# Slot mixture of experts: maxima and sums over the slots moved from TensorE to VectorE, and the first octet reordered

### What is the reference?

```python
x = _layernorm(x, norm_g, norm_b)
se = _layernorm(slot_embeds, slot_g, slot_b) * scale
logits = jnp.einsum('bnd,esd->bnes', x, se)
dispatch = jax.nn.softmax(logits, axis=1)
combine = jax.nn.softmax(logits.reshape(x.shape[0], x.shape[1], -1), axis=-1)
slots = jnp.einsum('bnd,bnes->besd', x, dispatch)
gate = jax.nn.gelu(jnp.einsum('besd,edf->besf', slots, Wg) + bg[None, :, None, :], approximate=False)
up = jnp.einsum('besd,edf->besf', slots, Wu) + bu[None, :, None, :]
eout = jnp.einsum('besf,efo->beso', gate * up, Wd) + bd[None, :, None, :]
eout = eout.reshape(eout.shape[0], -1, eout.shape[-1])
return jnp.einsum('bns,bso->bno', combine, eout)
```

### What does the change do?

Five things change. (1) The maximum over slots: `top` is turned in blocks of 32x32 by VectorE, reduced, the four quadrants of 32 partitions are brought together by short copies and reduced, spread again by short copies, and turned back as a broadcast. (2) The sum over slots goes the same way, into a number a token. The TensorE products for both, and the ScalarE copy of the row, are gone. (3) The pieces stand between the `hidden` operations of an octet's last two chunks and of the next octet's first one; at the end of the last octet, the pieces of its sum stand between the last `expert_out` and `finish`. (4) The scores of the next octet start one chunk earlier, x_hat moves from VectorE to ScalarE, and the turned x goes to PSUM bank M instead of G[1]. (5) The opening does scores and dispatch only; its running maximum is made partly after the dispatch and partly in the first chunk, whose GpSimd and combine work comes later. Of the 32 aggregations of batch statistics at the start of the block, 24 move into the attention stage.

```diff
-    AHEAD = ((), (), (0,), (1, 2), (3,), (4, 5), (6,), (7,))
+    AHEAD = ((), (0,), (1, 2), (3,), (4, 5), (6,), (7,), ())
...
-            x_stats(c, dve, s["aggr"])
+            for t in range(PAIRS - OP, PAIRS):
+                dve.bn_aggr(c.stats[:, t, :], c.bn[:, t, :]).then_inc(s["aggr"], 1)
...
+            def by_quadrant(source, turned, n, op, count):
+                dve.transpose(turned[:], source).then_inc(s[n + "_turned"], 1)
+                need(dve, s[n + "_turned"], count)
+                dve.tensor_reduce(quad[n][:, 0, :], turned[:].rearrange("p (b i) -> p b i", i=32), AX.X, op
+                                  ).then_inc(s[n + "_quad"], 1)
+            def together(n, out, op, count):
+                need(dve, s[n + "_quad"], count)
+                for q in range(1, Q):
+                    last = dve.tensor_copy(quad[n][0:32, q, :], quad[n][32 * q:32 * (q + 1), 0, :])
+                last.then_inc(s[n + "_together"], 1)
+                need(dve, s[n + "_together"], count)
+                return dve.tensor_reduce(out, quad[n][0:32].rearrange("p q b -> p b q"), AX.X, op)
...
+            def max_spread(o):
+                need(dve, s["mtok"], o + 2)
+                for q in range(1, Q):
+                    last = dve.tensor_copy(mtok[32 * q:32 * (q + 1), :], mtok[0:32, :])
+                last.then_inc(s["max_spread"], 1)
+            def max_rows(o):
+                need(dve, s["max_spread"], o + 2)
+                dve.transpose(mb[:].rearrange("p (b i) -> p b i", i=32), over(mtok[:], 32, 2)).then_inc(s["mb_ready"], 1)
...
+            def sum_spread(o):
+                need(dve, s["dtok"], o + 1)
+                need(dve, s["x_new"], o)
+                for q in range(Q):
+                    last = dve.tensor_copy(ra[32 * q:32 * (q + 1), :],
+                                           dtok[0:32, :].rearrange("p (t q) -> p t q", q=Q)[:, :, q])
+                last.then_inc(s["den"], 1)
...
+            def first_chunk():
+                hidden(0, 0, 0, 0)
+                first_top(3)
+                hidden(0, 0, 0, 1)
+                shift_dispatch(0, 0)
+                first_top(4)
+                hidden(0, 1, 0, 0)
+                first_top(5)
+                hidden(0, 1, 0, 1)
+                first_top(6, 7)
+                slots_low(0, 0)
+                expert_out(0, 0, 0)
+                dve.wait_ge(s["first_top"], CH - 1)
+                max_quadrants(-1)
+                sum_dispatch(0, 0)
+                max_column(-1)
+                max_spread(-1)
+                max_rows(-1)
...
             walk(dve, body)
             expert_out(LAST, 1, CH - 1)
+            sum_column(OCTETS - 1)
+            sum_spread(OCTETS - 1)
+            sum_inverse(OCTETS - 1)
             finish(OCTETS - 1)
...
+                    act.activation(xh[:, p, :], c.x[:, t, :], ACT.Identity, bias=shift[:, t:t + 1], scale=c.inv[:, t:t + 1]
+                                   ).then_inc(s["x_hat"], 1)
...
-                    if ch == CH - 1 and has_head(o):
-                        need(pe, s["lb_max"], 8 * (o + 2))
-                        need(pe, s["gelu"], 4 * k + 3)
-                        for t in range(OP):
-                            last = pe.transpose(G0[:, t, :], top[:, t * P:(t + 1) * P], c.ident[:])
-                        last.then_inc(s["top_t"], 1)
-                    if ch == CH - 1 and has_core(o):
-                        need(pe, s["ct_summed"], 7 * (o + 1))
-                        need(pe, s["hidden"], 4 * k + 3)
-                        for t in range(OP):
-                            last = pe.matmul(U[0][:, t:t + 1], total[:, t, :], ones[:], start=True, stop=True)
-                        last.then_inc(s["den"], 1)
...
-                    if ch == CH - 1 and has_head(o):
-                        need(pe, s["mtok"], o + 2)
-                        need(pe, s["gelu"], 4 * k + 4)
-                        pe.wait_ge(s["ident_r"], 1)
-                        for t in range(OP):
-                            last = pe.matmul(G[1][:, t * P:(t + 1) * P], mtok[:, t:t + 1].to_broadcast([P, P]), ident_r[:],
-                                             start=True, stop=True)
-                        last.then_inc(s["mb"], 1)
```

More of the change, by code:

```diff
@@ L917, in body @@
                                       ).then_inc(s["slot_lo"], 1)
+                    dve.wait_ge(s["bn"], OP * (OCTETS - 1))
+                    for t in range(OP, PAIRS - OP):
+                        dve.bn_aggr(c.stats[:, t, :], c.bn[:, t, :]).then_inc(s["late_aggr"], 1)
                     dve.wait_ge(s["first_hi"], 1)
@@ L1220, in stage_experts0 @@
         eo = [sb(f"expert_out{i}", [P, OP, D]) for i in range(2)]
+        bcol = sb("b_cols", [P, 2, EH])
+        ones, warm = sb("ones_col", [P, 1]), sb("warm_col", [P, 1])
+        nm = sb("neg_max_d", [P, CH, OB])
+        rb = sb("dispatch_inv", [P, OB])
+        ra = sb("combine_inv", [P, OP])
+        quad = {n: sb(f"{n}_by_quadrant", [P, Q, OT // 32]) for n in ("max", "sum")}
+        dtok = sb("sum_c", [P, OT // 32])
+        mtok = sb("max_c", [P, OT // 32])
+        shift = sb("x_shift", [P, PAIRS])
         media = MediaWeights(c, lined_up(nc))
@@ L1226, in stage_experts0 @@
         M = c.bank(ctx, "psM", [P, 2, 512], 2)
-        G0 = G[0][:].rearrange("p (t s) -> p t s", t=OP)
-        G1 = G[1][:].rearrange("p (t s) -> p t s", t=OP)
+        M1 = M[:, 1, :].rearrange("p (t s) -> p t s", t=OP)
         U1 = U[1][:].rearrange("p (t s) -> p t s", t=OP)
         DOWN = (DN[:], U1)
-        names = ("bd_loaded rows_loaded ones_ready ident_r aggr inv_a inv_b inv_done b_t b_ready "
-                 "x_hat x_scaled x_normed tx lnT_hi lnT_lo lb lb_max raw top_t mtok mb mb_ready "
+        names = ("bd_loaded rows_loaded ones_ready aggr inv_a inv_b inv_done shift_done b_t b_ready "
+                 "x_hat x_scaled x_normed tx lnT_hi lnT_lo lb lb_max raw first_top max_turned max_quad max_together mtok max_spread mb_ready "
                  "shifted eb_exp eb_sum eb_inv eb_normed td d_ready sl sl_hi sl_lo ct_sub ct_ready ct_summed "
-                 "w_hi w_lo den den_inv den_gated gate up gelu hidden down eo_ready combined x_new bn")
+                 "w_hi w_lo sum_turned sum_quad sum_together dtok den den_inv den_gated gate up gelu hidden down eo_ready combined x_new bn")
         s = {n: sem("b_" + n) for n in names.split()}
@@ L1292, in sum_combine @@
                 if ch == 1:
-                    need(pool, s["den"], o)
+                    need(pool, s["sum_turned"], o)
                 else:
@@ L1303, in body @@
                     k = o * CH + ch
-                    if has_core(o):
+                    if has_core(o) and (o, ch) != (0, 0):
                         if ch == 0:
@@ L1309, in body @@
                     if ch == 0 and has_head(o) and has_core(o):
-                        need(pool, s["x_hat"], o + 1)
+                        need(pool, s["x_hat"], OP * (o + 1))
                         need(pool, s["sl"], 8 * o)
@@ L1317, in body @@
                         pool.tensor_tensor(t[:], t[:], over(nb[:], OP, 1), ALU.add).then_inc(s["x_normed"], 1)
-                    if has_core(o):
+                    if (o, ch) == (0, 0):
+                        shift_combine(o, 0)
+                        shift_combine(o, 1)
+                    elif has_core(o):
+                        if (o, ch) == (0, 1):
+                            sum_combine(o, 1)
                         if ch < CH - 1:
@@ L1362, in column_max @@
                 if n == 1:
-                    need(dve, s["top_t"], o + 1)
-                if n > 0:
+                    need(dve, s["sum_quad"], o)
+                if n > 0 and has_core(o):
                     need(dve, s["lb_max"], j)
@@ L1368, in column_max, with first_top, bias_columns @@
                                   negate=True).then_inc(s["lb_max"], 1)
+            def first_top(*chunks):
+                for n in chunks:
+                    need(dve, s["first_top"], n - 1)
+                    dve.tensor_tensor(top[:], raw[:, 0, :] if n == 1 else top[:], raw[:, n, :], ALU.max
+                                      ).then_inc(s["first_top"], 1)
+            def bias_columns():
+                dve.wait_ge(s["b_t"], 1)
+                dve.tensor_copy(bcol[:], U[1][:, 0:2 * EH]).then_inc(s["b_ready"], 1)
@@ new lines, in shift_dispatch, with sum_dispatch @@
+            def shift_dispatch(o, ch):
+                k = o * CH + ch
+                n = (ch + 3) % CH
+                need(dve, s["raw"], k + 4)
+                need(dve, s["lb_max"], k + 4)
+                need(dve, s["td"], k + 2)
+                dve.tensor_tensor(eb[(ch + 1) % 2][:], raw[:, n, :].rearrange("p (b n) -> p b n", b=OB),
+                                  over(nm[:, n, :], SEQ, 2), ALU.add).then_inc(s["shifted"], 1)
+            def sum_dispatch(o, ch):
+                k = o * CH + ch
+                need(dve, s["eb_exp"], k + 4)
```

(189 more changed lines are left out.)

42 lines of the change are left out of this document (7 added, 35 removed).

### What did one profiled run look like?

How to read it: one execution, slowest core, us unless ns; L and a number is a source line. 1 busy time by engine, 2 the same in 40 slices (tenths; PEclk the granted TensorE clock), 3 DMA queues, 4 the chain that set the end, 5 groups by cost and what they waited for, 6 DMA issues and landing times. The chain is left out here.

```text
span 1505.8 us, 33716 instructions
## 1 busy us (share of the span) xinstructions
PE 1382.6 (92%) x12029; PEld 1174.4 (78%) x12029; DVE 953.5 (63%) x2374; ACT 1011.9 (67%) x2019; POOL 523.3 (35%) x510
## 2 busy tenths in 40 slices
PE   5898699899999999999999999988999999876995
PEld 4887588787888888888888888877778888754773
DVE  6998766765766767667667666552455555644455
ACT  5887587576677676776776767647778888633552
POOL 3112355322322322323223223302235555635553
PEclk9999899999999999999999999999999999988998
DMA  8200100499980000000000000031000000022235
GB/s 235 72 1 1 58 2 1 80 171 102 44 89 2 2 1 2 2 2 2 2 2 1 2 2 2 1 86 43 1 29 13 17 16 15 30 69 62 76 99 171
DMA packets 124980, 60.46 MB, mean 40 GB/s; under 512 B 41945, under 2 KB 120241, under 8 KB 124690
## 3 DMA queue, kind: packets, MB, share of 16 engines
q1 hardware_dynamic: 120274, 48.92, 19.1%
q0 software_dynamic: 4544, 9.38, 1.9%
HBM read 28.84 MB, written 29.44 MB: 39 GB/s over the span
## 5 line engine op out<-in xcount | busy, mean ns | idle before, releaser
L1349 DVE SCALAR_TENSOR_TENSOR hidden<-psU,b_cols,gelu 128x512 f32<-128x512 f32 x256 | 191.5, 750 | 173.7 <-ACT gelu L1474 101.4
L1474 ACT ACTIVATE gelu<-psG,b_cols 128x512 f32<-128x512 f32 x256 | 176.2, 689 | 112.1 <-PE psG L142 98.8
L1296 POOL TENSOR_TENSOR combine_sum<-combine_sum,combineT 128x512 f32<-128x512 f32 x48 | 63.3, 1318 | 298.5 <-ACT combineT L1488 298.5
L1325 POOL TENSOR_TENSOR dispatchT<-dispatchT,dispatch_inv 128x512 f32<-128x512 f32 x64 | 67.7, 1057 | 232.7 <-DVE dispatch_inv L1453 232.7
L1608 PE MATMUL psU<-w_down,hidden 128*64 128x128 f32 x2048 | 123.4, 273 | 0.0
L1608 PE MATMUL psDown<-w_down,hidden 128*64 128x128 f32 x2048 | 122.7, 273 | 0.0
L1861 POOL TENSOR_TENSOR probs<-probs,row_sum 128x512 f32<-128x512 f32 x64 | 66.3, 1035 | 143.7 <-DVE row_sum L1974 142.7
L1608 PEld LDWEIGHTS psU<-w_down,hidden 128*64 128x64 f32 x2048 | 113.2, 137 | 1.3 <-issue 1.2
L1608 PEld LDWEIGHTS psDown<-w_down,hidden 128*64 128x64 f32 x2048 | 113.9, 137 | 0.1
L140 PE MATMUL psG<-slots_hi,w_gate_hi 128*128 128x512 f32 x256 | 106.0, 414 | 3.0 <-issue 1.9
L140 PE MATMUL psU<-slots_hi,w_up_hi 128*128 128x512 f32 x256 | 101.7, 397 | 5.5 <-DVE expert_out L1355 4.7
(11 more groups left out here) (406 smaller groups left out, 3624.1 us busy)
## 6 DMA issues: line engine op xcount, KB each, us to landing
sorted_x<-empty_rows SPq DMA_DIRECT2D x1, 12736.0 KB, 84.4
tile_rows<-sorted_x SPq DMA_DIRECT2D x78, 65.0 KB
sorted_x<-empty_rows SPq DMA_DIRECT2D x1, 4544.0 KB, 33.7
expert_ys<-expert_y SPq DMA_DIRECT2D x16, 256.0 KB, 3.7
x<-in_x SPq DMA_DIRECT2D x8, 256.0 KB, 5.1
ctx<-in_ctx SPq DMA_DIRECT2D x8, 256.0 KB, 5.3
w_gate_raw<-in_L_ffn_Wg SPq DMA_DIRECT2D x1, 2048.0 KB, 10.8
w_up_raw<-in_L_ffn_Wu SPq DMA_DIRECT2D x1, 2048.0 KB, 16.0
```

What stands on the lines that cost most here:

```text
L1325: pool.tensor_tensor(e[:], e[:], over(rb[:], SEQ, 2), ALU.mult).then_inc(s["eb_normed"], 1)
L1349: dve.scalar_tensor_tensor(hid[e][:, half, :], U[half][:], bcol[:, 1, 4 * ch + 2 * e + half:][:, 0:1], gel[half][:], ALU.add, ALU.mult).th ...
L1474: act.activation(gel[half][:], G[half][:], ACT.Gelu, bias=bcol[:, 0, 4 * ch + 2 * e + half:][:, 0:1]).then_inc(s["gelu"], 1)
```

### How long did it take before?

| what | before |
|---|---|
| median of 3 runs | 1509.96 us (1508.77 to 1511.51) |
| the profiled execution: its time, its span | 1507.54 us, 1505.8 us |
| TensorE matmul busy | 1382.6 us, 92% of the span |
| VectorE busy | 953.5 us, 63% |
| ScalarE busy | 1011.9 us, 67% |
| GpSimd busy | 523.3 us, 35% |
| first expert block | about 156.8 to 1002 us of the span |

### What happened to the run time?

The edit hardly moved the run time (+0.31%).

The changed kernel is slower, by a little and clearly: median 1512.83 us against 1507.72 us of the kernel before, 37 runs of each, ratio 1.0031 with a 95% interval of 1.0024 to 1.0038. The forecast was 1491 us.

The account below looks back on a forecast made before the run. TensorE's own instructions were taken to set the octet rate, if VectorE gives each `hidden` in time. 14 + 0.9 + 2 + 4 - 2.5 - 1.5 = 17 us, with shared-bank waits 19 us: 1491 us, range 1483 to 1499.

Parts of the forecast that it names:

- What is removed: TensorE work gone at seven octet boundaries, 14 us, and the last octet's sum, 0.9 us, with x_hat off VectorE, 2 us.
- three TensorE pieces a boundary: At octet boundaries: turn of `top`, product with ones and spread (0.66, 0.95, 0.66 us) go, saving about 2.0 us each time.
- moving x_hat: At octet boundaries, x_hat leaves VectorE where the first `hidden` is due: some tenths saved each time, 2 us in all.
- The last 2 us: Whole kernel: a little likely gained from waits that shared banks caused, raising the gain from 17 to 19 us.
- What the pieces cost: VectorE at boundaries: about four more passes, roughly 3 us, nearly hide in idle before `hidden`; 0.4 us each, 2.5 in all.
- The other side: VectorE's pieces delay `hidden` over 3 us at every boundary, first chunk VectorE-bound, ending at 1514 us; slower had chance 0.04.
- The opening: Start of the block: first gate product some 8 us sooner, 4 us given back in the first chunk, net gain 4.
- The tail: At the very end, some ten short operations between the last `expert_out` and `finish` cost 1.5 us.

### Why the forecast of 1491 us was wrong

**The main cause.** In this kernel short VectorE copies within SBUF, 166 ns each when GpSimd rests, were held up for as long as a GpSimd instruction ran beside them. At each octet boundary but the first the seven copies of the slot sum fell together with GpSimd's scaling of dispatch, its subtractions for combine and its x_normed, and took 3.06 and 1.98 us instead of about 0.5 and 0.65. VectorE works in a fixed order, so `hidden` came late, and TensorE waited 1.15 and 1.01 us for it. With reductions over an axis of length one in place of all short copies, at the same places and with GpSimd unchanged, the kernel took 1495.03 us, where the kernel before took 1504.93 and the changed one some 1509.6 (an estimate, 1.0031 times that). With the copies kept and only GpSimd's first subtraction of an octet made to wait for them, it took 1490.73 us (some 4.4 us of its gain lie at the boundary after octet 0, where short `tensor_scalar` pieces that both kernels have had been held up in the same way). Two opposite edits, one at each side of the overlap, both brought the boundary from 14.5 to 11.8 us. That shows the overlap, and not the number of pieces, to be the cause. The Trainium skill, "SBUF — State Buffer", section "Who interferes with whom", says that VectorE's copies and `tensor_scalar` on fp32 in SBUF can take the ports shared with GpSimd, that whoever comes first holds them for its whole instruction, and that `tensor_reduce` never contends on this chip. By that rule the copies wait and the reductions do not, and these traces agree: 1010 ns against 158 ns for the same move of 16 columns.

**What is removed: right in the sum.** The forecast put three TensorE pieces a boundary at 2.0 us, 14 us in all, 0.9 us for the last octet, and another 0.3 us a boundary, 2 us in all, for moving x_hat (the normalising of x) off VectorE. TensorE's busy time fell by 13.0 us, and once the wait was gone the boundary took 11.8 us instead of the 14.15 us of before, 2.35 us less, against 2.3 forecast for both terms. The split was off: in the kernel before the `up` product behind x_hat came 0.32 us after its neighbour instead of 0.23, so x_hat cost it 0.1 us and not 0.3. The last 2 us, added to 17 for waits at shared banks, came from no row, and no run shows them.

**What the pieces cost: this is the step that failed.** The forecast set about four passes, roughly 3 us, against an idle time of 0.67 us ahead of each `hidden`, and allowed 0.4 us a boundary, 2.5 us for all of them. Measured, against a chunk of 11.8 us, were 2.7 us at the boundary and 0.6 us in the last chunk, 3.3 us an octet, more than the 2.45 us that TensorE gave up; with the slower spacing told below (0.8 us more) and a turn of x 0.3 us shorter, an octet went from 102.3 to 103.6 us. Of the 3.3 us the reductions took away 3.1, and 0.2 us was left in the last chunk. The pieces were priced by their size, as if nothing else ran. The full passes did cost what they were priced at: 0.70 us for a turn of 128x512, 0.69 us for its reduction. The tiny copies did not, and they were not priced at all.

**The row was there to be read.** The forecast used x_hat at 0.93 us for one 128x128 piece as a saving. Four such pieces took 1.10 us together where GpSimd rested and 3.47 us where it ran `combineT`. A quarter of the columns of a 0.69 us pass at 0.93 us says that something holds the instruction up (it was 0.28 us where GpSimd rested), and the change put seven copies in just that place. There the 3.47 us of x_hat had delayed an `up` product by 0.1 us only; the copies, in two groups of 3.06 and 1.98 us, were more than the slack of VectorE.

**The other side named the right place, and its size came close by luck.** It said that the pieces would delay `hidden` by over 3 us at each boundary, with a first chunk bound by VectorE, and give 1514 us; slower had a chance of 0.04. The delay was 3.3 us an octet and the time 1512.83. But it thought of the amount of work; the reductions, which are the same amount, show that this costs 0.2 us an octet.

**The opening: near in the net.** The forecast had the first gate product 8 us sooner and 4 us given back in the first chunk, net 4. It came at 169.10 instead of 178.08 us, 9.0 sooner; 5.6 us were given back, since the `slots` product at the end of octet 0 started at 270.19 instead of 273.54, net 3.35. Some of the 9.0 is clock, for which the forecast had no term: over 162:173 of the kernel before, with TensorE busy for 4.93 us, the granted clock was 0.53, nine score products came about every 0.43 us instead of every 0.23 and a turn took 1.09 us instead of 0.66, by my estimate 2.2 us together. In the changed kernel it was 1.00 over 150:200. How much of that TensorE would have waited for anyway, no run shows.

**The tail: right.** Short pieces behind the last `expert_out` were put at 1.5 us, less the 0.9 us of TensorE's sum. From the last `slots` product to the first instruction of the next stage 21.5 us passed instead of 21.1, net 0.4 against 0.6. GpSimd was idle there, and the three copies that bring the sum together took 0.52 us.

**Not thought of: a slower spacing of the large products.** Between neighbouring gate and up products, with no wait, TensorE took 0.2326 us instead of 0.2288, 0.1 us a chunk. With the tiles of the block back at their old addresses it took 0.2296, and an octet 0.5 us less. With both that and the reductions the kernel took 1488.35 us, 0.9894 of the kernel before. So most of the forecast's gain of 19 us (1509.96 to 1491) was there, 16.6 us (1504.93 to 1488.35), behind two effects that it did not have. The held-up copies are the larger one, 14.6 us from the estimated 1509.6 to 1495.03, and without them the change would have been a gain. Which tile's address matters, and how it acts on the spacing, stays open; and since the timed difference for placement alone, ratio 1.0017 (1.0004 to 1.0030) against 1.0031 (1.0024 to 1.0038), is not clear of the noise, for the intervals overlap, its size rests on the spacing and on the two kernels with reductions: 1495.03 us with the new addresses, 1488.35 us with the old ones.

### What carries over to other kernels?

Price a VectorE copy or `tensor_scalar` within SBUF by what GpSimd does at that moment, not by its size alone: before moving small pieces into a stretch, look in the trace for one of the same kind there and compare its time with the shortest of its kind. Where GpSimd is busy, a reduction over an axis of length one moved 16 columns in 0.16 us undisturbed, and to make GpSimd wait until the short pieces were through was as good here. When tiles are added or reordered, compare the spacing of back-to-back products with that of the kernel before.

### What was not expected of the hardware?

- The three 32x16 fp32 copies for one boundary took between 0.52 and 3.06 us together, 0.52 where GpSimd rested; one of them took up to 1.25 us, nearly the length of one GpSimd instruction over 128x512 (1.27 to 1.30 us).
- A wait is not only a copy's: with GpSimd held back at the boundary, the subtraction for dispatch, with both inputs in SBUF, came to stand beside `combineT` and took 1.32 us, and 0.68 us where it did not, in the changed kernel, while `hidden`, with one input in PSUM, stayed at 0.71 to 0.75 us in both kernels.
- The spacing of 128x512 products with no wait between them changed by 1.3% (0.2326 to 0.2296 us) with the addresses of tiles in SBUF alone, at the same granted clock of 1.00.
